# Unread matmuls on TensorE at the seams of a four-stage transformer layer

### Which function is being tuned?

```python
x = x + xattn(layernorm(x), ctx_512, Wq, Wkv_expand, Wout)      # 16 heads of 32, causal
x = x + attn(layernorm(x), W_cq, W_dq_nope, W_dq_rope, W_ckv, W_dk_nope, W_dv, W_krope, W_o)
x = x + ffn(layernorm(x), router_w, w_gate, w_up, w_down, sw_gate, sw_up, sw_down)

def attn(x, ...):          # latent attention, 16 heads, NOPE 128, ROPE 64, VD 128
    norm_q = rmsnorm(x @ W_cq, q_scale)
    norm_kv = rmsnorm(x @ W_ckv, kv_scale)
    ...
    return out @ W_o

def ffn(x, ...):           # h = rmsnorm(x)
    topv, topi = jax.lax.top_k(softmax(h @ router_w), 2)
    moe = sum over the two chosen of 8 experts of topv * (silu(h @ w_gate) * (h @ w_up)) @ w_down
    return moe + silu(h @ sw_gate) * (h @ sw_up) @ sw_down
```

### Which lines change?

A new function issues a number of matmuls that start and stop their own accumulation, in a PSUM bank whose contents are no longer, or not yet, needed. Nothing reads what they write. It is called at eight places: before the first stage's work (22), after its mean (10), at its end (24), in the second stage ahead of the first latent product (24), at its end (58, these float32r on 512 columns; all others are float32 on 128 columns), in the third stage before the last transposes (24) and at its end (24), and ahead of the first transposes of the experts (18). Two of the calls come with a new wait ahead of them.

```diff
+def keep_clock(nc, bank, a, b, times):
+
+    for _ in range(times):
+        nc.tensor.matmul(bank, a, b, start=True, stop=True)
...
                 if first(g):
                     average()
+                    keep_clock(nc, ring[0][:, 0:P], mean_of[:, :], mean_of[:, :], 10)
                 for m in range(HC):
...
+            pe.wait_ge(s["averaging"], 1)
+            keep_clock(nc, out_ps[:, 0:P], mean_of[:, :], mean_of[:, :], 22)
             body(0, False)
...
                 outputs(G - 1, t)
+
+            keep_clock(nc, pv_of(G - 1, TG - 1)[:, 0:P], ident, ident, 24)
...
                 if first(g):
+                    pe.wait_ge(s["xT_lo"], 1)
+                    keep_clock(nc, ring[0][:, 0:P], ident, ident, 24)
                     pe.wait_ge(s["wc_lo"], 1)
                 latent(g, 0)
...
             for t in range(TG):
                 scores(G - 1, t)
+
+            keep_clock(nc, qa_ps[0][:, :], wabs[0][:, 0, 0:P], wabs[0][:, 0, 0:H], 58)
...
             body(G - 1, True)
+            keep_clock(nc, pv_ps[0][:, 0:P], ident, ident, 24)
             transposes(G - 1)
...
                 shared_down(G - 1, t)
+            keep_clock(nc, pv_ps[0][:, 0:P], ident, ident, 24)
...
+            keep_clock(nc, y_ps[0][:, 0:P], ident, ident, 18)
             transposes(0, 0)
```

### What does the profiler show before the change?

One profiled execution on the slowest core, in us unless ns is written; L12 is line 12 of the kernel. 1 busy time (PEld: TensorE's weight loads), 2 busy tenths in 40 slices (PEclk: granted clock), 3 DMA queues, 4 the chain that ended last, 5 costly groups with the idle time before them and its releaser, 6 DMA issues. The chain is left out here.

```text
span 1821.6 us, 31921 instructions
## 1 busy us (share of the span) xinstructions
PE 1710.6 (94%) x9730; PEld 1297.5 (71%) x9731; DVE 981.0 (54%) x2291; ACT 754.4 (41%) x1405; POOL 597.5 (33%) x501
## 2 busy tenths in 40 slices
PE   6999999699999999958999999999998699999996
PEld 4777777577777777735887877877876466667664
DVE  4777676647767777665434544534434333333332
ACT  4667666454555554534323233233221133333332
POOL 6333432023323443331323324324241223333232
PEclk9999999899999999989999999999999899999998
DMA  5443233322234433157636545546454677775553
GB/s 193 147 148 121 98 98 139 141 70 88 79 98 121 121 91 91 60 177 224 176 96 191 177 123 164 158 144 193 111 177 169 221 175 184 175 187 105 103 100 58
DMA packets 135678, 250.14 MB, mean 137 GB/s; under 512 B 14736, under 2 KB 32016, under 8 KB 134160
## 3 DMA queue, kind: packets, MB, share of 16 engines
q1 hardware_dynamic: 109648, 190.03, 34.0%
q0 software_dynamic: 15344, 35.53, 9.9%
q10 hardware_dynamic: 10640, 24.01, 4.2%
HBM read 144.79 MB, written 93.73 MB: 131 GB/s over the span
## 5 line engine op out<-in xcount | busy, mean ns | idle before, releaser
L1911 DVE TENSOR_TENSOR slab<-lv_pv,slab 128x512 fp32r<-128x512 f32 x128 | 88.1, 690 | 238.5 <-ACT slab L1768 236.9
L1768 ACT CAST slab<-lv_pv 128x512 fp32r<-128x512 f32 x128 | 75.0, 588 | 336.8 <-PE lv_pv L2160 336.8
L2405 POOL DMA_INDIRECT out<-ex_y,ex_row_id x71 | 110.2, 1552 | 283.0 <-DMA out<-ex_y,ex_row_id 141.3
L128 PE MATMUL lv_out<-slab 128*128 128x512 f32 x512 | 202.4, 395 | 0.0
L130 PE MATMUL lv_out<-slab 128*128 128x512 f32 x512 | 201.8, 394 | 0.0
L129 PE MATMUL lv_out<-slab 128*128 128x512 f32 x512 | 200.5, 392 | 0.0
L1696 POOL TENSOR_SCALAR lv_wx_low<-lv_wx_low,rms_w 128x512 f32<-128x512 f32 x32 | 50.1, 1566 | 285.5 <-DMA wx<-lv_wx_low 221.8
L2491 DVE TENSOR_TENSOR ex_gated<-ex_gu_ps,ex_gated 128x256 f32<-128x256 f32 x71 | 30.2, 425 | 196.9 <-ACT ex_gated L2436 196.9
L2548 PE MATMUL ex_y_ps<-ex_wd,ex_aT 128*128 x284 | 133.7, 593 | 0.7 <-ACT ex_y L2447 0.7
L2447 ACT ACTIVATE ex_y<-ex_y_ps,ex_share 128x512 f32<-128x512 f32 x71 | 49.0, 691 | 185.1 <-issue 177.1
L128 PE MATMUL ex_gu_ps<-slab,ex_hT 128*128 x284 | 118.6, 418 | 2.7 <-DVE ex_hT L2486 2.3
(11 more groups left out here) (335 smaller groups left out, 4293.6 us busy)
## 6 DMA issues: line engine op xcount, KB each, us to landing
lv_probs<-probs SPq DMA_DIRECT2D x96, 256.0 KB, 4.6
front<-hx ACTq DMA_DIRECT2D x71, 258.0 KB, 3.6
ls_qr<-ls_turned SPq DMA_DIRECT2D x128, 128.0 KB, 2.4
probs<-ls_parts SPq DMA_DIRECT2D x64, 256.0 KB, 2.3
slab<-wx SPq DMA_DIRECT2D x48, 256.0 KB, 3.6
front<-in_xT SPq DMA_DIRECT2D x8, 1024.0 KB, 5.6
front<-in_x SPq DMA_DIRECT2D x8, 1024.0 KB
xa_xres<-in_x SPq DMA_DIRECT2D x8, 1024.0 KB, 5.2
```

What stands on the lines that cost most here:

```text
L128: nc.tensor.matmul(out, a[0], b[0], start=first, stop=False)
L1768: nc.scalar.copy(oT[0][:, t % 2, :, b * S:(b + 1) * S], pv_ps[b % 2][:, :].rearrange("p (h q) -> p h q", h=NH)).then_inc(s["o_hi"], 1)
L1911: nc.vector.tensor_tensor(oT[1][part], pv_ps[b % 2][:, :].rearrange("p (h q) -> p h q", h=NH), oT[0][part].bitcast(F32), ALU.subtract).the ...
L2405: nc.gpsimd.indirect_dma_start(out_dram, bass.IndirectOffsetOnAxis(ap=row_id[:, i:i + 1], axis=0), y[:, i % 2, :], None, compute_op=ALU.ad ...
```

### How long did it take before?

| | |
|---|---|
| median of 3 | 1825.84 us (1822.5 to 1829.96) |
| profiled execution | 1823.29 us, span 1821.6 us |
| TensorE matmul busy | 1710.6 us, 94% |
| VectorE, ScalarE, GpSimd busy | 981.0, 754.4, 597.5 us |
| granted TensorE clock, mean | 0.978 |

### What was expected?

TensorE was taken as the bound inside stages, chains of loads, splits and barriers at the seams. Terms 3 + 1.6 - 5 + 0 + 1 + 2 gave about 3 us, to 1823; predicted 1822 us, range 1813 to 1829.

### What happened to the run time?

Run time stayed within half a per cent, up by 0.26%.

| | before | after |
|---|---|---|
| median of 20 | 1825.18 us (1821.49 to 1831.2) | 1828.72 us (1826.05 to 1835.94) |
| ratio to before | | 1.0026 (95%: 1.0015 to 1.0036) |
| span of the profiled execution | 1821.6 us | 1827.4 us |

What follows compares the result with a forecast made beforehand.

Steps and rivals of the forecast that it cites:

- the sum: Whole kernel: 3 + 1.6 - 5 + 0 + 1 + 2 = about 3 us gained, to 1823, leaning to 1822.
- This step: 24 matmuls before the first latent product, behind the xT wait: 7.4 us on the path, 2.0 given back, minus 5 us.
- 4.6 us of gains that were forecast at three other places: Gains of 1.6 us at the fold, 1 us before 1395.40 and 2 us before 1433.29.
- The start of the kernel: First stage, 22 and 10 matmuls: keys gain 2.0 us, queries 1.7, some lost in later waits: 3 us.
- The first barrier: 24 matmuls after the first stage's last output: fold gains 2.2 us less up to 0.8 of delay: 1.6 us.
- The step that failed: Fold at 340.14, start of the second stage: 2.2 us gained at full clock, before up to 0.8 of delay.
- The end of the second stage: 58 matmuls end near 813, 4.6 us idle before 817.45, clock has fallen again: 0, at best 2.4 us.
- The last transposes of the third stage: 24 matmuls fit into the 5.41 us before 1395.40, gaining 1 us behind ScalarE and VectorE.
- The last barrier: 24 and 18 matmuls bridge 9.56 us before 1433.29, barrier 0.5 us late; transposes and first product gain 2.6: 2 us.
- The three steps that failed: Gains of 1.6 us at the fold, 1 us before 1395.40 and 2 us at the experts' start.

### Why was the prediction wrong?

The prediction was a gain of about 3 us, to 1822 us, within a range up to 1829; the change costs 0.26% (0.15% to 0.36%), 4.7 us, and took 1828.72 us. The direction was wrong. That the time still lies inside the range, 0.3 us from its end, is owed to the width of the range and not to the sum.

**Main cause of the loss: 24 unread matmuls that stand behind the last wait, not in it.** Ahead of the first latent product TensorE waits for the low part of xT. The matmuls were put behind that same event: in the changed kernel the wait ends at 354.77 us and the product starts at 361.98. Alone they cost 0.25%, 4.6 us; without them the rest of the change measures 0.9996 (0.9984 to 1.0007) of the kernel before. Moved ahead of the event, into the 5.7 us in which VectorE still splits weights and xT, the kernel measures 0.9987 (0.9974 to 1.0000), 7.1 us less than with them behind it. This step was foreseen, and its size was right: forecast 7.4 us less 2.0 given back, measured in the changed kernel 7.2 us less 2.1. (The 0.22 us for one matmul is the distance between starts; eight in 1.95 us, as quoted for it, would be 0.24.) So the sum did not fail by this loss, but by 4.6 us of gains that were forecast at three other places and did not come.

**The start of the kernel: right.** Three microseconds were forecast for the 22 matmuls while the first loads land and the 10 behind the mean. Alone they gain 3.3 us (1.6 to 4.9); the first product of the keys takes 0.47 and not 0.77 us and the queries start 1.9 us earlier. The traces follow 1.6 to 1.8 us of this into the second group of the first stage; the rest of the 3.3 us is not located.

**The first barrier: wrong, forecast 1.6 us gained.** The forecast was 2.2 us for a fold of the weights at full clock, less up to 0.8 us for 24 matmuls that end as the barrier used to open. The delay came as allowed for: the barrier opens about 1.04 us after the last engine, which is now TensorE, and the fold started 9.47 us after the last output product in every kernel that had them, 8.65 us in every one that did not. The step that failed is the 2.2 us: the fold was priced as TensorE's own chain, but ScalarE reads the first folded weights only when the scales have landed, 3.1 to 3.2 us behind the barrier as a rule and 4.2 or 4.3 us in two executions. From the last output product to the end of the wait for xT the four kernels with these matmuls and the four without take 25.8 us alike on the average. Alone they cost 0.18% (0.04% to 0.32%), more than these stretches explain.

**The end of the second stage: right.** The 58 matmuls end near 820 us, the granted clock falls at about 823, and the fold of the third stage starts at 823.97 with 0.50 as before. No effect was forecast (58 unread matmuls end 4.6 us before the barrier opens and the clock falls again; 4.3 us were measured where the clock stayed up ahead of them, 3.6 us in the changed kernel). They were not run alone; in the traces, where the clock stayed up ahead of it, the barrier opened 24.73 to 24.75 us after the last scores began, with and without them.

**The last transposes of the third stage: wrong, forecast 1 us gained.** They finish earlier at 2.4 GHz, and the router product behind them starts 5.11 us after their start, as it does at 1.2 GHz (1395.40 to 1400.51 before, 1399.69 to 1404.80 after; 5.10 or 5.11 us in all eight kernels). This call was not run alone either. ScalarE first normalises four tiles in 2.93 us and only then casts the transposed ones; TensorE's idle time before the router grew from 1.43 to 2.33 us. These two lines of the changed kernel's timeline show the order:

```profile
1398.83 2.93 ACT L1798 ACTIVATE front<-lv_x,lv_row 128x512 f32<-128x512 f32 x4 [21.42 <-DVEq L1959]
...
1401.66 2.01 ACT L1804 CAST slab<-lv_ring 128x512 fp32r<-128x512 f32 x4
```

**The last barrier: wrong, forecast 2 us gained.** A barrier 0.5 us late was allowed for; it opens 2.9 us late in the changed kernel (13.8 and not 10.9 us after the down projection begins), because the 24 matmuls start only when the down projection ends, that projection lost 1.6 us to a clock fall, and the barrier follows TensorE by 1.1 us. The experts' first transposes and product then win back about 2.4 us, which was forecast as 2.6. Even that is not certain: in two of the four kernels with these calls the clock fell again in the 1.6 us wait ahead of the first expert product, which then ran at 1.2 GHz as before. Alone, the two calls at this barrier measure 1.0005 (0.9994 to 1.0015).

The three steps that failed (1.6, 1 and 2 us of forecast gain) were all terms of full clock where TensorE does not set the pace, or of slack at a barrier. With them at zero, the forecast 3 us at the start stand against 5 us lost ahead of the latent product, and the sum has the measured sign. The four parts that were run alone (3.3 us gained, 3.3, 4.6 and 0.9 us lost) add up to 5.5 us lost, against 4.7 measured for the whole change; each has an interval of about 2 to 3 us to either side.

What stays open: the clock fell in the changed kernel's trace behind three waits of 1.5 to 2.2 us (near 376, 799 and 1424 us) where it did not fall before; the kernel before has one behind a wait of 2.32 us at 849.6 us. The same falls occur in kernels without the matmuls in question: near 1427 us in the kernel with the latent matmuls alone, and behind the waits near 370, 792 and 1420 us in the one with the start alone. So they are not tied to a call that stands next to them. From the first rope product of the second stage to the scores after its last wait, where no call stands, the eight kernels take 420.2 to 423.2 us, and the four whose clock fell at that rope product are the four longest. Three of these four have the matmuls of the first barrier, against one of the other four. Whether the calls make such falls more frequent, and whether that is the unexplained part of the 3.3 us of the first barrier, one trace for each kernel does not settle.

### What carries over to other kernels?

Put matmuls that only hold the clock ahead of the event that ends the wait, in a bank free by then, and have them end before it: behind it each costs its full length, here 24 took 7.2 us to save 2.1. Ahead of a barrier compare their end with the last engine's end, not with the opening. Before pricing a colder clock, look at who reads the product: where another engine's chain or a load sets the pace, a faster TensorE only waits longer.

### What did the runs show of the hardware?

- Matmuls that nobody reads bring the clock up as others do: over the 24 matmuls ahead of the latent product (354.77 to 361.98 us in the changed kernel) the granted clock is 0.50 from 354 to 358 us, 0.84 from 358 to 360 and 1.00 behind. The Trainium skill, "TensorE: Matmul & The Clock Gate", section "What's actually happening", says that the throttled state is the default and that activity releases it, with two levels; the trace agrees (0.50 and 1.00, averages between them only in stretches with a change).
- A wait of 2.23 us ahead of the same product (the last down projection) was followed by a fall in the changed kernel, in the one without the latent matmuls, and in those with the latent matmuls alone, the last barrier alone and the start alone; it was followed by none in the kernel before, in the one with the latent matmuls inside the wait, and in the one with the first barrier alone. A short wait does not make the clock fall every time, nor does it leave it up every time.
- The barrier between two stages opened 1.04 to 1.11 us after the last unread matmul, wherever TensorE was the last engine: 1.04 or 1.05 us at the first barrier, 1.11 us at the last.
